# Window attention: maximum subtracted on leaving PSUM, attend matmuls in 32-column tiles, TensorE's stage written out

**Profiler page.** How to read it: one execution, slowest core, us unless ns; L and a number is a source line. 1 busy time by engine, 2 the same in 40 slices (tenths; PEclk the granted TensorE clock), 3 DMA queues, 4 the chain that set the end, 5 groups by cost and what they waited for, 6 DMA issues and landing times. The chain is left out here.

```text
span 855.2 us, 37742 instructions
## 1 busy us (share of the span) xinstructions
PE 777.2 (91%) x13396; PEld 567.6 (66%) x13396; DVE 560.9 (66%) x1921; ACT 499.1 (58%) x1035; POOL 286.7 (34%) x366
## 2 busy tenths in 40 slices
PE   8899982599999999999999999999999999879996
PEld 6666661267777777777777777777777777744443
DVE  2577786057667666676776677666767667766663
ACT  3455542256666566655666665666556665538885
POOL 6455553432332322233323323222232231014443
PEclk9999995589999999999999999999999999969999
DMA  3454541111111111111111111111111111002222
GB/s 90 94 113 111 112 107 40 44 47 50 45 46 43 45 45 45 44 39 45 45 45 45 40 43 45 45 45 43 40 45 45 45 46 40 3 1 47 48 48 56
DMA packets 97876, 44.04 MB, mean 51 GB/s; under 512 B 72297, under 2 KB 96745, under 8 KB 97833
## 3 DMA queue, kind: packets, MB, share of 16 engines
q1 hardware_dynamic: 94632, 40.15, 19.1%
q0 software_dynamic: 3200, 3.33, 1.9%
HBM read 9.81 MB, written 8.42 MB: 21 GB/s over the span
## 5 line engine op out<-in xcount | busy, mean ns | idle before, releaser
L1068 ACT ACTIVATE probs_t<-bank 128x512 f32<-128x512 f32 x128 | 76.5, 597 | 168.4 <-PE bank L784 168.4
L800 PEld LDWEIGHTS bank<-v,probs_t 128*64 128x64 f32 x4096 | 129.9, 138 | 52.6 <-issue 38.9
L784 PE MATMUL bank<-consts_a_sb,probs 128*128 128x128 f32 x1024 | 142.3, 282 | 17.7 <-ACT probs L1056 17.7
L1056 ACT ACTIVATE probs<-bank 128x512 f32<-128x512 f32 x256 | 138.2, 592 | 22.5 <-PE bank L774 21.7
L800 PE MATMUL bank<-v,probs_t 128*64 128x18 f32 x4096 | 142.6, 212 | 0.7 <-ACT probs_t L1068 0.7
L784 PEld LDWEIGHTS bank<-consts_a_sb,probs 128*128 128x128 f32 x1024 | 109.8, 141 | 27.1 <-ACT probs L1056 21.0
L877 DVE TENSOR_REDUCE tile_max<-bank 128x8 f32<-128x512 f32 x128 | 82.4, 686 | 68.3 <-PE bank L763 68.3
L649 POOL TENSOR_TENSOR tokens_lower<-tokens_c,tokens_upper 128x512 f16<-128x512 f32 x32 | 37.1, 1158 | 199.8 <-ACT tokens_upper L1021 199.8
L873 DVE TENSOR_REDUCE nmax<-bank 128x8 bf16<-128x512 f32 x128 | 82.3, 685 | 19.8 <-PE bank L763 19.6
L896 DVE COPY probs_t<-bank 128x512 f32<-128x512 f32 x128 | 87.5, 684 | 0.0
L774 PE MATMUL bank<-nmax,ident 128*128 128x512 bf16 x256 | 77.6, 383 | 2.6 <-DVE nmax L882 1.4
(11 more groups left out here) (132 smaller groups left out, 1423.2 us busy)
## 6 DMA issues: line engine op xcount, KB each, us to landing
q_rows<-qk_parts SPq DMA_DIRECT2D x384, 32.0 KB, 1.9
k_rows<-qk_parts SPq DMA_DIRECT2D x380, 32.0 KB, 1.9
x_in<-x_rows SPq DMA_DIRECT2D x32, 128.0 KB, 2.4
x_rows<-x SPq DMA_DIRECT2D x32, 128.0 KB, 2.4
out<-y SPq DMA_DIRECT2D x96, 32.0 KB
xw<-x_rows POOLq DMA_DIRECT2D x64, 32.0 KB, 2.3
xw<-x_rows SPq DMA_DIRECT2D x64, 32.0 KB
out<-y POOLq DMA_DIRECT2D x32, 32.0 KB, 2.1
```

The costliest lines, as they stand in the source:

```text
L784: last = pe.transpose(ps_pt[h2][:, n * 128:(n + 1) * 128], probs[h2][:, n * 128:(n + 1) * 128], K["ident"])
L800: last = pe.matmul(ps_o[64 * a:64 * a + 64, head * NV:(head + 1) * NV], probs_t[h2][:, tile * 128 + a * N:tile * 128 + (a + 1) * N], vw[:, ...
L1056: act.activation(probs[h2][:, :], ps_s(u, h2), ACT.Exp).then_inc(probs_ready, 1)
L1068: act.activation(probs_t[1][:, :], ps_pt[1], ACT.Copy).then_inc(turned1_copied, 1)
```

**Timings so far.**

- median of 3 runs: 853.0 us
- profiled execution: time, span: 856.8 us, 855.2 us
- window stage (153 to 735 us): 582 us
- in it, busy: PE, PEld, DVE, ACT, POOL: 553.9, 423.4, 388.9, 350.9, 169.7 us
- in it, granted clock of TensorE: 0.98
- busy in the whole span: PE, DVE, ACT, POOL: 777.2, 560.9, 499.1, 286.7 us
- instructions on PE in the whole span: 13396

**Task.**

```python
def first(x):
    q, k, v = x @ wq + bq, x @ wk + bk, x @ wv + bv
    return gamma * softmax(q @ k^T over the row) @ v + x

def second(x):                                  # x: B, H, W, C
    t = ln(x, norm1_w, norm1_b) cut into windows of 64 tokens
    q, k, v = t @ qkv_w.T + qkv_b by heads
    out = softmax(q @ k^T * 8 ** -0.5 + rpb_table[REL_IDX]) @ v
    f = rfft(t, axis=tokens, norm="ortho"); f = concat(f.real, f.imag)   # 66 rows
    outf = the same attention on f, without the table
    xr = irfft(outf as complex, n=64, norm="ortho")
    x = x + (out + xr) @ proj_w.T + proj_b
    h = gelu(ln(x, norm2_w, norm2_b) @ fc1_w.T + fc1_b)
    return x + h @ fc2_w.T + fc2_b
```

**Change tried.** The maximum is no longer added in PSUM by a matmul: VectorE takes it for both banks in one instruction and adds its negative while it writes the scores to SBUF (`below_max`). These are turned, and ScalarE's exponential reads the turned scores from PSUM and writes what attend uses, so that both copies go. Attend uses four 32-column tiles where it used two of 64 columns. The bias of the values goes into the projection's bias once, at the start. The upper parts of queries and keys and the inverse transform's copy move from VectorE to ScalarE. The statistics of the second norm are kept as halves and combined for all strips behind the stage. The projections stand at other places in TensorE's program, and that program is written out for all 32 strips.

```diff
...
+def combine_halves(nc, tag, stats, mv):
...
+            even, odd = stats[:, :, :, 1], stats[:, :, :, 4]
+            dve.tensor_tensor(apart[:, :, :], even, odd, ALU.subtract).then_inc(halves_read, 1)
+            dve.tensor_tensor(both[:, :, :], even, odd, ALU.add).then_inc(halves_read, 1)
+            dve.tensor_tensor(spread[:, :, :], stats[:, :, :, 2], stats[:, :, :, 5], ALU.add).then_inc(halves_read, 1)
+            dve.wait_ge(halves_read, 1)
+            dve.scalar_tensor_tensor(square[:, :, :], apart[:, :, :], 0.25, apart[:, :, :], ALU.mult, ALU.mult
+                                     ).then_inc(squared, 1)
+            dve.wait_ge(halves_read, 3)
+            dve.tensor_scalar(mv[:, :, :, 0], both[:, :, :], 0.5, None, ALU.mult).then_inc(combined, 1)
+            dve.wait_ge(squared, 1)
+            dve.scalar_tensor_tensor(mv[:, :, :, 1], spread[:, :, :], 1 / C, square[:, :, :], ALU.mult, ALU.add
+                                     ).then_inc(combined, 1)
...
+        pb = sbuf("proj_b_with_values", [128, C])
...
-        probs = [sbuf(f"probs1_{t}", [128, 512]) for t in range(2)]
-        probs_t = [sbuf(f"probs_t1_{t}", [128, 512]) for t in range(2)]
+        below = sbuf("below_max", [128, 2, 2, 512])
+        probs_t = sbuf("probs_t1", [128, 2, 2, 512])
...
+        ps_pair = lambda unit: bank[:, 2 * (unit % 2):2 * (unit % 2) + 2, :].rearrange("p h (n j) -> p (h n) j", j=N)
...
             def queries(t):
                 wait(pe, xc_lower_ready, t + 1)
+                if not isinstance(t, int) or t > 1:
+                    wait(pe, v_ready, t * 2)
...
-                if isinstance(t, int) and t < 2:
-                    wait(pe, k_ready, 1 + 2 * t)
+                if isinstance(t, int) and t == 0:
+                    wait(pe, k_ready, 1)
+                elif exists(t, 1):
+                    wait(pe, tokens_ready, (t + 2) * 3)
                 else:
-                    wait(pe, x2_ready, t - 1)
+                    wait(pe, cs_ready, STRIPS)
...
             def const_scores(t):
+                if isinstance(t, int) and t == 1:
+                    wait(pe, k_ready, 2)
+                if isinstance(t, int) and t == 2:
+                    wait(pe, k_ready, 3)
+                wait(pe, x2_ready, t - 2)
...
-                wait(pe, probs_ready, (unit - 1) * 2)
+                wait(pe, below_ready, unit - 1)
...
-            def shift(t, u):
+            def turn(t, u):
                 unit = t * UNITS + u
+                wait(pe, below_ready, unit + 1)
                 for h2 in range(2):
-                    wait(pe, nmax_ready, unit * 2 + h2 + 1)
-                    pe.matmul(ps_s(u, h2), ident16[:, :], nmax[:, u, h2, :].unsqueeze(2).broadcast_to([128, 8, N]),
-                              start=False, stop=True, skip_group_check=True).then_inc(shifted, 1)
-            def turn(t, u):
-                unit = t * UNITS + u
-                for h2, copied in enumerate((turned0_copied, turned1_copied)):
-                    wait(pe, probs_ready, unit * 2 + h2 + 1)
-                    wait(pe, copied, unit)
+                    wait(pe, probs_ready, unit * 2 + h2 - 1)
                     for n in range(4):
-                        last = pe.transpose(ps_pt[h2][:, n * 128:(n + 1) * 128], probs[h2][:, n * 128:(n + 1) * 128],
-                                            K["ident"])
+                        last = pe.transpose(ps_pt[h2][:, n * 128:(n + 1) * 128],
+                                            below[:, u % 2, h2, n * 128:(n + 1) * 128], K["ident"])
                     last.then_inc(probs_turned, 1)
             def attend(t, par, u):
@@ -792,16 +825,18 @@
                     wait(pe, v_ready, (t + 1) * 2)
                 if gp == 0:
                     wait(pe, on_ready, t * 2 + beta)
-                for h2, copied in ((1, turned1_copied), (0, turned0_copied)):
-                    wait(pe, copied, unit + 1)
+                for h2 in range(2):
+                    wait(pe, probs_ready, unit * 2 + h2 + 1)
                     for tile in range(4):
                         head = tile * 4 + 2 * gp + h2
-                        for a in range(2):
-                            last = pe.matmul(ps_o[64 * a:64 * a + 64, head * NV:(head + 1) * NV],
-                                             probs_t[h2][:, tile * 128 + a * N:tile * 128 + (a + 1) * N],
-                                             vw[:, par, beta * 2 + a, head, :], start=True, stop=True)
+                        for c in range(4):
+                            last = pe.matmul(ps_o[32 * c:32 * c + 32, head * NV:(head + 1) * NV],
+                                             probs_t[:, u % 2, h2, tile * 128 + 32 * c:tile * 128 + 32 * c + 32],
+                                             vw[:, par, beta * 2 + c // 2, head, :], start=True, stop=True)
                     last.then_inc(attended, 1)
+            pe.wait_ge(prepared, 3)
+            pe.matmul(ps_pt[0][:, 0:C], bvt[0:C, :], K["proj_w"][0:C, 0:C], start=True, stop=True).then_inc(pb_made, 1)
...
-            shift(0, 0)
             def body(s, par):
                 for u in range(UNITS):
                     after = following(s, par, u)
+                    if after:
+                        scores(*after)
                     if u == 0 and exists(s, -1) and exists(s, 1):
-                        wait(pe, v_ready, (s + 1) * 2)
                         const_scores(s + 1)
+                    if u == 2 and exists(s, 2):
+                        queries(s + 2)
+                    if u == 3 and exists(s, -1):
+                        inverse(s - 1, 1 - par)
+                    turn(s, u)
+                    if u == 0 and exists(s, 2):
+                        transform(s + 2)
+                    if u == 1 and exists(s, 1):
+                        values(s + 1, 1 - par)
                     if u == 2 and exists(s, 2):
                         keys(s + 2)
                     if u == 3 and exists(s, -1):
                         project(s - 1)
-                    if after:
-                        scores(*after)
-                    turn(s, u)
-                    if u == 0 and exists(s, 2):
-                        transform(s + 2)
-                    if u == 1 and exists(s, 2):
-                        queries(s + 2)
-                    if u == 2 and exists(s, -1):
-                        inverse(s - 1, 1 - par)
-                    if u == 3 and exists(s, 1):
-                        values(s + 1, 1 - par)
-                    if after:
-                        shift(after[0], after[2])
                     attend(s, par, u)
-            each_strip(pe, body)
+            for s in range(STRIPS):
+                body(s, s % 2)
...
             def maximum(t, par, u):
                 unit = t * UNITS + u
-                for h2 in range(2):
-                    wait(dve, scores_made, unit * 2 + h2 + 1)
-                    wait(dve, shifted, unit * 2 - 6)
-                    tile = ps_s(u, h2).rearrange("p (n j) -> p n j", j=N)
-                    if u < 2:
-                        dve.tensor_reduce(nmax[:, u, h2, :], tile, AX_X, ALU.max, negate=True).then_inc(nmax_ready, 1)
-                        continue
-                    wait(dve, nmax_ready, (unit - (3 if u == 2 else 1)) * 2 + h2 + 1)
-                    dve.tensor_reduce(tmax[:, h2, :], tile, AX_X, ALU.max, negate=True).then_inc(tmax_ready, 1)
-                for h2 in range(2) if u >= 2 else ():
-                    wait(dve, cs_ready, t + 1)
-                    wait(dve, cdiff_ready, t)
-                    wait(dve, tmax_ready, t * 4 + (u - 2) * 2 + h2 + 1)
-                    dve.tensor_tensor(nmax[:, u, h2, :], tmax[:, h2, :], ncs[:, par, (u - 2) * 2 + h2, :], ALU.min
-                                      ).then_inc(nmax_ready, 1)
+                wait(dve, scores_made, unit * 2 + 2)
+                if u < 2:
+                    wait(dve, below_ready, unit)
+                    dve.tensor_reduce(nmax[:, u, :, :].rearrange("p h n -> p (h n)"), ps_pair(u), AX_X, ALU.max,
+                                      negate=True).then_inc(nmax_ready, 1)
+                    return
+                wait(dve, nmax_ready, unit)
+                dve.tensor_reduce(tmax[:, :, :].rearrange("p h n -> p (h n)"), ps_pair(u), AX_X, ALU.max, negate=True
+                                  ).then_inc(tmax_ready, 1)
+                wait(dve, cs_ready, t + 1)
+                wait(dve, cdiff_ready, t)
+                wait(dve, tmax_ready, t * 2 + (u - 2) + 1)
+                dve.tensor_tensor(nmax[:, u, :, :], tmax[:, :, :], ncs[:, par, (u - 2) * 2:(u - 1) * 2, :], ALU.min
+                                  ).then_inc(nmax_ready, 1)
+            def subtract(t, u):
+                unit = t * UNITS + u
+                wait(dve, nmax_ready, unit + 1)
+                wait(dve, probs_turned, (unit - 1) * 2)
```

(141 more changed lines are left out.)

8 lines of the change are left out of this document (1 added, 7 removed).

**Estimate beforehand.** TensorE was taken to bound the window stage: 18.1 - 2.1 - 0.6 = 15.4 us, plus 0.5, about 15.9 us a strip. 32 strips save 70 us, shaded to 61 us for SyncE's issuing: 792 us, range 768 to 826.

**After the run.** The kernel now needs 2.6% more time.

The changed kernel takes 877.3 us (median of 4 runs, 874.2 to 878.6) where the kernel before takes 853.0 us in the same comparison: ratio 1.026, 95% interval 1.023 to 1.029, so 24 us slower. The forecast was 792 us.

A forecast was written before the change was run, and what follows sets the result against it.

The forecast's parts named there:

- TensorE's strip falls from 18.1 to some 15.9 us: Window stage: dropping four shifts saves 2.1 us a strip, the exponential gap 0.6 us; 0.5 us stays open between turn and attend.
- the case feared as slower: Attend group takes 2.1 us if each of 64 matmuls costs as before; strip 20.1 us, kernel 917 us; slower given 0.08.
- VectorE stays off the path: Window stage: maximum 1.28 us a unit, subtraction about 1.2 us; VectorE totals about 13 us a strip, running a unit ahead.
- Loop code and the statistics at the end are worth a microsecond or two, either way.: TensorE's loop code and the statistics at the end were expected to change the time by a microsecond or two.
- SyncE's issuing is close at 14.5 us a strip, and the last rows must land a strip and a quarter after the query matmuls.: SyncE's row DMA issues, 7.49 and 6.98 us a strip; so the strip can hardly fall below 15.4 us.

**Why the prediction was wrong.**

The forecast was 792 us; 877 us was measured. The direction was wrong as well.

*TensorE's strip falls from 18.1 to some 15.9 us.* Right: taking out the matmuls that added the maximum leaves a strip of 15.6 us (median of those without a wait for the rows, at full clock). The attend group, taken as unchanged at 1.04 us, fell to 0.67 us; the case feared as slower, each of the doubled attend matmuls costing what one cost before, didn't come. But those 0.37 us four times a strip gave nothing: with 64-column tiles such a strip is 15.6 us in the loop and 15.7 us written out.

*VectorE stays off the path.* Right for the attend time that was assumed: the subtraction takes 1.22 us as estimated, and with 64-column tiles, written out, TensorE waits for it 3.2 us in the whole stage. With the faster attend it waits 17.6 us for the subtraction and 12.8 us more for ScalarE's copy of the values.

*"Loop code and the statistics at the end are worth a microsecond or two, either way."* This is the step that failed. Writing TensorE's program out brings 113 blocks of 16 KB into the stage by DMA, and nearly every one holds up one of SyncE's row DMA issues, from 0.59 us to mostly 0.9 to 1.9 us. By itself that costs 42 us: the new order with 64-column tiles takes 822.4 us with TensorE's loop and 864.3 us written out.

*SyncE's issuing is close at 14.5 us a strip, and the last rows must land a strip and a quarter after the query matmuls.* Mis-sized: the row read for the keys held 11 of the 12 issues, all 24 took 15.1 us, and with the held-up ones it was 17.7 us, above TensorE's new 15.6 us. The strip and a quarter was named but never set against the rows' whole path. Measured, the new order leaves 18.6 us, where the old one left 25.3 us. The path takes 20.2 us with no issue held up (3.7 us to the first issue, 15.1 us of issues, 1.4 us to the scores) and some 22.8 us with 17.7 us of issues. The kernel with 64-column tiles and the loop has the attend time that was assumed and only 14 fetched blocks, at the stage's start and end, and it took 822 us, inside the range but 30 us above the forecast: TensorE waited 22.7 us for the rows and ran at half rate for 27 us. That this is due to the projection's new place is read from the trace; no run puts it back.

The main cause of the loss is therefore that the rows of queries and keys land too late: their 24 DMAs a strip are issued by one queue, which the fetches of the written-out program slow down, and the new order gives them less time. TensorE waits 69.7 us for them, and in or behind these waits its clock falls to 1.2 GHz, for 102 us of the stage. Two runs show it from either side. With only 4 of the 24 DMAs issued by GpSimd, and the same blocks fetched, the kernel takes 831.0 us instead of 877.3. And the old kernel, whose longer strip and earlier projection leave the rows room, isn't touched by 84 blocks in the stage when its program for TensorE is written out: 854.5 us against 855.0.

The loop alone is no remedy: with 32-column tiles and the loop back the kernel takes 943.6 us, as the doubled matmuls make the body too long to be kept and it is fetched again in every turn, with a wait of 3.9 us on average at the turn (13 waits, 50.1 us). So the narrow tiles don't pay here in either form: of the four combinations, 64 columns in a loop is the best (822 us) and 32 columns in a loop the worst (944 us), with 864 us and 877 us written out. Written out, they bring 113 blocks instead of 82 and the kernel is 13 us slower with them, while the strip without a wait stays at 15.6 to 15.7 us.

Open: by what path a fetched block delays an issue of another queue (the runs show only that they coincide and that both go together), and what the changed kernel would take with the query projection at its old place. TensorE's short idle times inside groups, 7.1 us of the stage, each end 1.4 to 1.5 us after a block has landed, which points to fetches of its own; no run tests it apart.

**What to carry to other kernels.**

Before taking work off the busiest engine, add up the whole period of every queue that feeds it, DMA issues included, all of them and not the group on view: here 15.1 us of issues stood behind 18.1 us of matmuls. Do the same for the path from the matmul that makes the data to its first use, and look at what a moved matmul takes from it: here it went from 25.3 to 18.6 us, and the path needed 20.2 us. Ask of each saving which engine comes next: the 1.5 us a strip that narrower tiles took off TensorE went into waits for VectorE and ScalarE. Count the instructions that an edit adds to a long loop: doubled matmuls can push its body out of the instruction store, and writing it out instead turns the program into DMA traffic that takes time from the queues. In the kernel before, whose queue had room, that cost nothing (ratio 1.001).

**What the runs showed of the hardware.**

- A 16 KB block of instructions is fetched in 0.88 to 1.5 us, and a DMA issue on SyncE at that moment mostly takes 0.9 to 1.9 us instead of 0.59 us, on average 0.7 us more. The Trainium skill (Runtime: NRT & Kernel Launch, Instruction fetch mechanics) calls the cost of crossing a block mostly hidden: it was in the kernel before, written out (ratio 1.001), and wasn't in the new order (42 us).
- A loop of two strips with 32-column tiles, 7.3 blocks when written out, was fetched again in every turn, nine blocks each time; with 64-column tiles, 5.3 blocks when written out, none came from 242 to 684 us.
- Attend in four 32-column tiles takes 0.67 us for a unit where two 64-column tiles take 1.04 us, with twice the matmuls.
- In the changed kernel the granted clock was at 1.2 GHz in 18 stretches of 3.4 or 6.8 us, 16 of them with waits of 2.6 to 5.2 us for the rows: 102 us of the stage in all, 164 us with the loop back, none in the kernel before. With the loop and 64 columns even a wait of 1.2 us was followed by such a stretch in four cases, and by none in five.
